# Which earlier add an indirect add into the output waits for, in a mixture-of-experts stage

## The edit

Before an add, GpSimd now waits for the add two tiles back (`scattered[k]`), and then for a count of the other semaphore that comes from a table: with an equal expert in tile j - 1 it is 16 lower, so that the add of tile j - 1 need not have landed; with another expert it is the count of before. VectorE makes the table from the tile's experts, once; GpSimd reads an entry of it into a register for each add from the fourth on. Padding rows of even and odd tiles go to two different padding tiles, so that two adds in flight never meet there.

```diff
+                same = experts_f[:, 2, 1:NJ]
+                link(dve.tensor_tensor(same, ex[:, 1:NJ], ex[:, 0:NJ - 1], ALU.is_equal))
+                link(dve.scalar_tensor_tensor(out=experts[:, 3, 1:NJ], in0=same, scalar=-16.0,
+                                              in1=iota[0:1, E + NJ + 1:E + 2 * NJ], op0=ALU.mult, op1=ALU.add))
...
-            pool.dma_start(io["xn_pad"], blank_row).then_inc(pad_store, 16)
-            pool.dma_start(io["out_pad"], blank_row).then_inc(pad_store, 16)
+            for i in range(2):
+                pool.dma_start(io["xn_pad"](i), blank_row).then_inc(pad_store, 16)
+                pool.dma_start(io["out_pad"](i), blank_row).then_inc(pad_store, 16)
...
             def scatter(j, k):
 
+                other = pool.value_load(experts[0:1, 3, j:j + 1], min_val=16, max_val=8 * NJ + 8) if j >= 3 else 16 * ((j + 1) // 2)
                 pool.wait_ge(y_ready, j + 1)
                 if j == 0:
                     for q in range(2):
                         pool.wait_ge(acc_store[q], 16 * B)
-                wait_alone(pool, scattered[1 - k], 16 * ((j + 1) // 2), passed)
+                wait(pool, scattered[k], 16 * (j // 2))
+                wait_alone(pool, scattered[1 - k], other, passed)
                 pool.indirect_dma_start(io["out_rows"], bass.IndirectOffsetOnAxis(ap=slots[:, j, 0:1], axis=0),
                                         y_out(j), None, compute_op=ALU.add).then_inc(scattered[k], 16)
...
-    iota = np.concatenate([np.arange(E), np.arange(NJ)])
+    iota = np.concatenate([np.arange(E), np.arange(NJ), 16 * ((np.arange(NJ) + 1) // 2)])
...
-        "blank": np.broadcast_to(np.stack([NT * P + np.arange(P), np.zeros(P)], 1)[:, None], (P, NJ, 2)).astype(np.int32)}
+        "blank": np.stack([(NT + np.arange(NJ)[None, :] % 2) * P + np.arange(P)[:, None], np.zeros((P, NJ))],
+                          2).astype(np.int32)}
```

More of the change, by code:

```diff
@@ L953, in ffn_stage @@
         table_at = sb("table_at", [P, 2, NT], I32)
-        experts_f = sb("experts_f", [1, 2, NJ], F32)
-        experts = sb("experts", [1, 3, NJ], I32)
+        experts_f = sb("experts_f", [1, 3, NJ], F32)
+        experts = sb("experts", [1, 4, NJ], I32)
         ends = sb("ends", [1, E], I32)
@@ L1172, in y_of @@
                 if j == 1:
-                    act.wait_ge(pad_store, 32)
+                    act.wait_ge(pad_store, 64)
                 if j >= 4:
@@ L1408, in _ @@
             pool.wait_ge(table_loaded, 16)
-            pool.wait_ge(pad_store, 32)
+            pool.wait_ge(pad_store, 64)
             pool.wait_ge(chunk_low, NM)
@@ L1567, in build @@
     scratch = {n: nc.dram_tensor(n, shape, dt).ap() for n, shape, dt in (
-        ("gate_s", (P, B, 2, DIM), F32), ("x1_s", (NT, P, DIM), F32), ("xn_s", ((NT + 1) * P, DIM), F32),
+        ("gate_s", (P, B, 2, DIM), F32), ("x1_s", (NT, P, DIM), F32), ("xn_s", ((NT + 2) * P, DIM), F32),
         ("xt_s", (NT, P, 2, DIM), F32), ("table_s", (P * NJ, 2), I32), ("expert_s", (E, P, EXW), F32),
@@ L1631, in build @@
         "x1_row": lambda t: pick(scratch["x1_s"], t, "a p c -> (a p) c"),
-        "out_row": lambda t: out_tiles[t], "out_pad": out_tiles[NT], "out_rows": out,
-        "xn_rows": scratch["xn_s"], "xn_pad": xn_tiles[NT],
+        "out_row": lambda t: out_tiles[t], "out_pad": lambda i: out_tiles[NT + i], "out_rows": out,
+        "xn_rows": scratch["xn_s"], "xn_pad": lambda i: xn_tiles[NT + i],
         "table": scratch["table_s"].rearrange("(p j) o -> p j o", p=P), "table_cells": scratch["table_s"],
@@ L1649, in build @@
             "ring": sb("ring", [P, 4 * EXW], F32R),
-            "iota": sb("iota", [P, E + NJ], F32), "token": sb("token", [P, NT], I32),
+            "iota": sb("iota", [P, E + 2 * NJ], F32), "token": sb("token", [P, NT], I32),
             **{n: [ctx.enter_context(nc.semaphore(f"{n}{k}")) for k in range(2)]
@@ L1680, in shape_constants @@
         "ones": np.ones((P, P), np.float32), "decay": decay.reshape(P, 3, DIM).astype(np.float32),
-        "iota": np.broadcast_to(iota.astype(np.float32), (P, E + NJ)),
+        "iota": np.broadcast_to(iota.astype(np.float32), (P, E + 2 * NJ)),
         "token": (np.arange(NT)[None, :] * P + np.arange(P)[:, None]).astype(np.int32),
-        "blank": np.broadcast_to(np.stack([NT * P + np.arange(P), np.zeros(P)], 1)[:, None], (P, NJ, 2)).astype(np.int32)}
+        "blank": np.stack([(NT + np.arange(NJ)[None, :] % 2) * P + np.arange(P)[:, None], np.zeros((P, NJ))],
+                          2).astype(np.int32)}
 def kernel(x, ctx_2048, g_xattn, g_ffn, L0_xattn_Wh, L0_xattn_wg_w, L0_xattn_wo_w, L0_xattn_gn_gamma,
@@ L1714 @@
            for n, v in arrays.items()}
-    out = nc.dram_tensor("out_dram", ((NT + 1) * P, DIM), F32, kind="ExternalOutput").ap()
+    out = nc.dram_tensor("out_dram", ((NT + 2) * P, DIM), F32, kind="ExternalOutput").ap()
     build(nc, aps, out)
```

## The program it belongs to

```python
logits = x @ gate_w.T                       # 8 experts
probs = softmax(logits)
routing_weights, selected = top_k(probs, 2) # normalised to sum 1
out = (silu(x @ shared_gate.T) * (x @ shared_up.T)) @ shared_down.T
g = einsum('nh,eih->nei', x, expert_gate)   # 352 wide per expert
u = einsum('nh,eih->nei', x, expert_up)
y = einsum('nei,ehi->neh', silu(g) * u, expert_down)
out = out + einsum('neh,ne->nh', y, combine)  # combine: the two weights of a token
x = x + tanh(g_ffn) * out
```

## The kernel as it stood

| what | value |
|---|---|
| time, median of 3 runs | 1180.41 us (1176.11 to 1182.92) |
| time of the profiled execution | 1184.38 us |
| span of the profiled execution | 1182.4 us |
| TensorE matmuls busy | 1061.8 us (90% of the span) |
| GpSimd busy | 574.3 us (49%) |
| VectorE busy, ScalarE busy | 601.9 us (51%), 496.4 us (42%) |
| indirect adds into the output (L1427) | 71, 4.9 us from issue to landing (median) |
| first and last of them start | 766.1 us, 1173.2 us |

### Its profile

The page is one execution under the profiler, slowest core; times in us unless marked ns, Lnnn a source line. Parts: engine busy times, 40 slices in busy tenths (PEclk is TensorE's granted clock), DMA queues, the critical chain, the costliest instruction groups (busy, mean ns, idle before and its releaser), DMA issues. The chain is left out here.

```text
span 1182.4 us, 21222 instructions
## 1 busy us (share of the span) xinstructions
PE 1061.8 (90%) x6586; PEld 954.7 (81%) x6586; DVE 601.9 (51%) x1170; ACT 496.4 (42%) x953; POOL 574.3 (49%) x531
## 2 busy tenths in 40 slices
PE   5999997799999999699999999899988988988980
PEld 4999887788898988688999999788877777877770
DVE  6756755577777677476555555333223223322220
ACT  3433455445555655244444444334333333333330
POOL 7889861756557564017773001144444444444442
PEclk7999999788899898799999999999999999999995
DMA  9998865686656664636699998588888877555543
GB/s 360 327 312 299 288 229 195 268 301 226 235 191 219 213 229 163 241 96 195 193 325 319 315 327 274 163 199 209 199 198 188 197 158 176 98 89 90 92 72 44
DMA packets 102508, 251.58 MB, mean 213 GB/s; under 512 B 13184, under 2 KB 21888, under 8 KB 101664
## 3 DMA queue, kind: packets, MB, share of 16 engines
q1 hardware_dynamic: 65760, 160.93, 40.0%
q0 software_dynamic: 24704, 63.93, 24.5%
q10 hardware_dynamic: 11968, 25.69, 5.8%
HBM read 146.30 MB, written 104.21 MB: 212 GB/s over the span
## 5 line engine op out<-in xcount | busy, mean ns | idle before, releaser
L1524 PE MATMUL mm_ps<-ring,xt 128*128 x1136 | 197.0, 326 | 3.6 <-issue 2.2
L1524 PEld LDWEIGHTS mm_ps<-ring,xt 128*128 128x128 f32 x1136 | 188.1, 190 | 11.9 <-issue 6.3
L1450 PEld LDWEIGHTS mm_ps<-xt,ring 128*128 128x128 f32 x1408 | 179.6, 191 | 17.0 <-issue 9.2
L1450 PE MATMUL mm_ps<-xt,ring 128*128 128x256 f32 x1408 | 181.7, 282 | 8.8 <-DMA xt<-xt_s 8.2
L1351 DVE SCALAR_TENSOR_TENSOR h<-silu,mm_ps 128x352 f32<-128x352 f32 x71 | 37.0, 521 | 244.4 <-ACT silu L1158 244.4
L1539 PE MATMUL mm_ps<-ring,ht_split 128*128 (+1 forms) x426 | 119.6, 417 | 9.6 <-issue 7.7
L1427 POOL DMA_INDIRECT out_dram<-pair,slots x36 | 57.3, 1591 | 115.5 <-issue 104.2
L1539 PEld LDWEIGHTS mm_ps<-ring,ht_split 128*128 128x128 f32 (+1 forms) x426 | 77.2, 191 | 36.3 <-issue 24.4
L1427 POOL DMA_INDIRECT out_dram<-route,slots x35 | 55.6, 1589 | 104.6 <-issue 87.1
L903 PE MATMUL y_ps<-ring 128*128 128x512 f32 x384 | 96.6, 409 | 7.7 <-DVE ring L780 7.7
L1462 PE MATMUL mm_ps<-ring,a_split 128*128 128x512 f32 x352 | 97.5, 396 | 3.3 <-DVE a_split L1316 3.3
(11 more groups left out here) (183 smaller groups left out, 1915.9 us busy)
## 6 DMA issues: line engine op xcount, KB each, us to landing
ring<-expert_s SPq DMA_DIRECT2D x36, 640.0 KB, 5.7
x_in<-x_dram SPq DMA_DIRECT2D x32, 512.0 KB, 6.0
xt_s<-xt_split SPq DMA_DIRECT2D x32, 512.0 KB, 2.6
xt<-xt_s SPq DMA_DIRECT2D x32, 512.0 KB, 5.9
ring<-shared_s SPq DMA_DIRECT2D x4, 2112.0 KB, 10.3
pair<-gu_dram SPq DMA_DIRECT2D x24, 352.0 KB, 5.0
ct_in<-ctx_t_dram SPq DMA_DIRECT2D x16, 512.0 KB, 6.6
c_in<-ctx_dram SPq DMA_DIRECT2D x16, 512.0 KB, 6.6
```

The source lines that it names most:

```text
L1450: mm = pe.matmul(gu_shared(k, side), ring[:, at:at + P], xt[:, b % 2, :, p, c * P:(c + 1) * P], start=(c == 0 and p == 0), stop=(c == KC - ...
L1524: mm = pe.matmul(gu_routed(k, side), xt[:, k, 0, p, c * P:(c + 1) * P], ring[:, bass.ds(r * EXW + at, INT)], start=(c == 0 and p == 0), st ...
```

## Timing with the edit

Change in run time: -4.0%.

The kernel with the change takes 1133.23 us (median of 4 runs, 1132.27 to 1134.74), the kernel before 1180.58 us (median of 4, 1176.11 to 1182.92): 0.9604 times, 95% interval 0.9574 to 0.9635, 47 us less. The profiled execution took 1132.27 us, its span is 1130.4 us.

A forecast was written before the change was run, and what follows sets the result against it. The prediction took the serial order of GpSimd's output adds to set the routed stage's pace. It took 28 us of TensorE idle time plus 19 us at the end, together 47 us, off 1180.4 us: 1133 us, range 1120 to 1154 us.

The forecast's parts named there:

- the serial adds set TensorE's pace: Routed stage: each add starts only after the previous one landed, making fetches late; 5.72 us per tile against 5.13 us.
- The 28 us of idle time in the routed stage: TensorE idle time expected to go in the routed stage: 22.4 us of fetch waits and some 6 us of late starts.
- The 19 us at the end: After the matrix work: last add expected to start some 3 us later, not 22 us, saving 19 us.
- full waits at a change of expert are absorbed: Routed stage: full waits stay at the seven changes of expert, and four output buffers absorb them.
- GpSimd then needs only its own issue time: Inside one expert: 1.59 us per add, about as much for a fetch and gaps, well under 5.13 us per tile.
- The sum: Whole kernel: routed-stage idle time and end gain together 47 us, taken from 1180.4 us, giving 1133 us.
- The named danger: GpSimd's adds: register read dearer than the wait, or overlapping adds slowed; 0.3 us per tile, about 1202 us; slower 0.04.

## Looking back

### Why the prediction came out right, and where a step of it missed

The main cause is the removed wait. With it put back on every add and all else of the change kept, the kernel took 1198.65 us, 1.0086 times the kernel before on the same chip, where the change as made measures 0.9604 on another chip.

- **That the serial adds set TensorE's pace** was right. Before, adds started some 5.7 us apart (median) and TensorE waited 22.4 us for fetches issued behind late adds; after, they start about 5.05 us apart, at TensorE's own pace, no fetch wait is left, and ahead of 49 of the 71 adds GpSimd's idle time now ends with ScalarE's result and not with an add that lands.
- **The 28 us of idle time in the routed stage** were right in size: TensorE's idle time there fell from 35.0 to 5.9 us, by 29.1 us.
- **The 19 us at the end** were right: from the end of the matrix work to the end of the span it was 31.5 us before and 12.6 us after. With only the last five adds serial again, the last add started 11.4 us after the matrix work, against 3.4 us after the change and, before it, 22.2 us on one chip and 18.8 us on the other. So about 7 to 11 us are the backlog that no longer forms and 8 us the overlap at the very end.
- **That full waits at a change of expert are absorbed** was right. The longest distance of two adds after is 8.3 us (811.80 to 820.10 us), the distance right behind it is 3.2 us, and TensorE's total idle time stays at 5.9 us.
- **That GpSimd then needs only its own issue time** was the step that missed in the mechanism. Overlapping adds do slow each other. In the change as made the longest time from issue to landing rose from 6.6 to 9.5 us, and its median while weights are being loaded from 4.9 to 5.4 us; TensorE's 5.9 us of idle time show that it costs little there, and the usual wait is for the add two tiles back, some 10.1 us earlier. With the full wait kept at every second add, the kernel took 1155.57 us, about two thirds of the gain, since each full wait then stood behind an overlapped and, while weights were being loaded, often slower add.
- **The sum left terms out, and that it still came to 1133.23 us is partly luck.** It held TensorE's busy time in the routed stage fixed, and that fell by 9.4 us, from 366.1 to 356.7 us for the same 2051 matmuls. The mean granted clock there was 0.99 before and 1.00 after, and there are fewer stalls between matmuls that else overlap; no run separates the two. It held the time ahead of the routed matrix work fixed, and that grew by 5.4 us. And its terms were read from an execution 3.8 us slower than the median from which they were taken off. The first of these makes the kernel faster than the sum says, the other two slower. The side work, too, stood at zero: with the full wait put back, all that is left of the change cost 8.4 us against the kernel before, and 0.39% (0.10% to 0.68%) without the register read. How much of that the change as made still pays was not measured.
- **The named danger**, a register read dearer than the wait that it replaces, is likely real in kind and small in size: about 0.1 us per add when the adds are serial (5.93 against 5.82 us apart, one execution each), not the 0.3 us of the warning. In the change as made two adds, at 823.30 and 868.69 us, start only 0.30 us after the fetch in front, with the read in that gap, the same gap that stands ahead of a fetch without a read.

The Trainium skill, "DMA: Bandwidth & Descriptors", section "Anatomy of one DMA — SWDGE (gpsimd) path", says that the fixed cost of such a transfer is mostly the wait until the last write is confirmed, and that a wait for it sits with the issuing engine. The trace agrees on where the wait sits: an add occupies GpSimd for 1.59 us and lands 4.9 us after its issue, and in the serial chain at the end GpSimd sat idle for 3.8 to 4.1 us ahead of each of the last four adds. How much of that is the confirmation and how much the moving of the bytes, no run here shows. By the page's fit, 2.0 us plus bytes over 436e3 per us, an add of 128 rows of 2 KB is estimated at 2.6 us; the measured 4.9 us, which include the issue, decide.

Adds of different experts, which can hit the same output row, still wait for each other. The Trainium skill, "DMA: Bandwidth & Descriptors", section "Rules for kernel authors", says that an accumulating transfer reads its destination and writes it later, and that another accumulate's write that lands in between is lost. No run here shows that.

### What to carry to other kernels

When an engine waits for each transfer to land before it issues the next, compare issue plus landing with the pace of the engine that should be the limit; a chain only slightly slower (5.7 against 5.05 us here) cost its difference tile by tile and a backlog at the end. Break the chain by waiting for the transfer before last, where the data allow it, and do it for nearly all of them: releasing every second one kept only two thirds of the gain. Then put the old wait back alone in the new code, which shows a price of the side work that the net gain hides (8.4 us here, where one kernel moved by 6 us between two sessions).

### What the runs showed of the hardware

With two accumulating indirect transfers in flight, some land later while other traffic is heavy. The time from issue to landing of the adds from 780 to 1000 us (expert weights being loaded), before the change and after it:

```profile
DMA to landing us min/median/max: 4.7/4.9/6.6
```

```profile
DMA to landing us min/median/max: 4.5/5.4/9.5
```

The same from 1000 to 1120 us (loads done), before and after. The share of time that the DMA engines were busy after the change was 0.88 from 820 to 880 us and 0.58 from 1000 to 1060 us.

```profile
DMA to landing us min/median/max: 4.5/4.9/5.9
```

```profile
DMA to landing us min/median/max: 4.5/4.7/5.8
```

The Trainium skill, "DMA: Bandwidth & Descriptors", section "Issuing engines are not separate DMA queues", says that transfers of all issuing engines run on the same 16 DMA engines and interleave. The lines fit that, but no run here changes the other traffic alone.

The stage of the shared experts, whose matmuls the change does not touch, ran them 1.6% slower with it, 1277 for 1298 in 180 us without a stall and at granted clock 1.00, and 1.3% slower on a second chip. Every run that had the table, the larger constants and the second padding tile shows it (1275 to 1277 in 180 busy us), and neither of the two traces of the kernel before does (1298, and 1288 in 179.25 busy us). Which of these matters stays open.
